# The last slot tile of the gathering joins the fourth chunk in the cell passes of a four-layer graph network kernel

## The diff under test

The gathering has six chunks instead of seven. The last slot tile's two matmuls stand behind the 16 of the fourth chunk (c = 3) and write to other columns: `ps_last`, the free columns 192 to 383 of the bank that the next cell's first visit will use. They have their own wait, on `s_done` (VectorE has read the visit that used that bank two cells before), and their own semaphore step. ScalarE copies `ps_last` behind the fourth chunk's copy. The first visit's last six matmuls (slot tiles 20 to 24 and the spilled rows) stand in a row in chunk 5. The load of the schedule words stands behind chunk 4. The number of semaphore steps per cell stays seven, in another order.

```diff
@@ cell_pass
+            ps_last = [ps_all[0:2 * CAP, at + PARTS * D:at + 2 * PARTS * D] for at in (2048, 2560)]
+            chunks = SLOT_TILES // PICK
+            n_pick = chunks + 1
-            n_pick = -(-SLOT_TILES // PICK)
@@ scalar
-                        for c in range(n_pick):
-                            hold(act, s_gathered, (g0 + r) * n_pick + (c + 1))
-                            of = ps_pick[(r + c) % 2][:, :, 0:PARTS * D]
-                            if c < n_pick - 1:
-                                nc.scalar.copy(picked[r % 2][:, c * PICK:(c + 1) * PICK, :], of).then_inc(s_evicted, 1)
-                            else:
+                        for c in range(chunks):
+                            hold(act, s_gathered, (g0 + r) * n_pick + (c + 1 + (c > 3)))
+                            nc.scalar.copy(picked[r % 2][:, c * PICK:(c + 1) * PICK, :],
+                                           ps_pick[c % 2][:, :, 0:PARTS * D]).then_inc(s_evicted, 1)
+                            if c == 3:
+                                hold(act, s_gathered, (g0 + r) * n_pick + 5)
                                 nc.scalar.copy(picked[r % 2][0:2 * CAP, SLOT_TILES - 1, :],
-                                               of[0:2 * CAP, 0, :]).then_inc(s_evicted, 1)
+                                               ps_last[r % 2]).then_inc(s_evicted, 1)
@@ tensor
+                    def pick_window(k, w, to):
+                        return nc.tensor.matmul(to[w % 4 * CAP:(w % 4 + 1) * CAP, :], gather_hot[k][:, w * CAP:(w + 1) * CAP],
+                                                split[:, w, :, :].rearrange("p i d -> p (i d)"), start=True, stop=True)
                     def gather(it, r, c):
                         k, g = (r + 1) % 2, it * CELL_STEP + (r + 1)
                         if c == 0:
                             hold(pe, s_cell[k], (it * (CELL_STEP // 2) + ((r + 1) // 2 + 1)) * 16)
                         hold(pe, s_evicted, g * n_pick + (c + 1))
-                        for q in range(PICK):
-                            for j in range(4):
-                                w = (c * PICK + q) * 4 + j
-                                if w < WINDOWS:
-                                    last = nc.tensor.matmul(...)
+                        for w in range(c * PICK * 4, (c + 1) * PICK * 4):
+                            last = pick_window(k, w, ps_pick[c % 2][:, w // 4 - c * PICK, 0:PARTS * D])
                         last.then_inc(s_gathered, 1)
+                        if c == 3:
+                            hold(pe, s_done, g + 1)
+                            for w in range(chunks * PICK * 4, WINDOWS):
+                                last = pick_window(k, w, ps_last[k])
+                            last.then_inc(s_gathered, 1)
@@ tensor, body
-                        for c in range(n_pick):
+                        for c in range(chunks):
-                                if c == n_pick - 1:
+                                hold(pe, s_evicted, (g0 + r) * n_pick + (7 if c < 4 else c + 4))
+                                if c == chunks - 1:
                                     hold(pe, s_spilled, g0 + (r + 1))
-                                hold(pe, s_evicted, (g0 + r) * n_pick + (c + 3))
                                 last = segment(ps_first[k], k, 0, picked[k], rows_of,
-                                               range(c * PICK, (c + 1) * PICK if c < n_pick - 1 else SLOTS_OF))
-                            if c == n_pick - 2 and there(it, r, 1):
+                                               range(c * PICK, (c + 1) * PICK if c < chunks - 1 else SLOTS_OF))
+                            if c == chunks - 2 and there(it, r, 1):
                                 following()
```

More of the change, by code:

```diff
@@ L1374, in gather @@
                         hold(pe, s_evicted, g * n_pick + (c + 1))
-                        for q in range(PICK):
-                            for j in range(4):
-                                w = (c * PICK + q) * 4 + j
-                                if w < WINDOWS:
-                                    last = nc.tensor.matmul(
-                                        ps_pick[(r + 1 + c) % 2][j * CAP:(j + 1) * CAP, q, 0:PARTS * D],
-                                        gather_hot[k][:, w * CAP:(w + 1) * CAP],
-                                        split[:, w, :, :].rearrange("p i d -> p (i d)"), start=True, stop=True)
-                        last.then_inc(s_gathered, 1)
+                        for w in range(c * PICK * 4, (c + 1) * PICK * 4):
+                            last = pick_window(k, w, ps_pick[c % 2][:, w // 4 - c * PICK, 0:PARTS * D])
+                        last.then_inc(s_gathered, 1)
+                        if c == 3:
[3 more added lines that the diff above has]
+                            last.then_inc(s_gathered, 1)
                     def body(it, r, words, following):
```

## The computation

```python
msg = h[src]                                              # 200,000 rows of 64 floats
agg = jax.ops.segment_sum(msg, dst, num_segments=n_nodes)
```

## The kernel as it stood

| | |
|---|---|
| median of three runs | 8393.72 us |
| profiled execution, its own time | 8393.79 us |
| profiled execution, span from the first to the last instruction | 8392.1 us |
| busy share of the span: TensorE matmul, VectorE, ScalarE, GpSimd | 57%, 53%, 24%, 40% |
| mean granted TensorE clock | 0.734 |
| first, second, third cell pass, from about to about | 5616 to 6546, 6644 to 7415, 7568 to 8350 us |

### Its profile

The page is one execution under the profiler, slowest core; times in us unless marked ns, Lnnn a source line. Parts: engine busy times, 40 slices in busy tenths (PEclk is TensorE's granted clock), DMA queues, the critical chain, the costliest instruction groups (busy, mean ns, idle before and its releaser), DMA issues. The chain is left out here.

```text
span 8392.1 us, 233180 instructions
## 1 busy us (share of the span) xinstructions
PE 4773.5 (57%) x79177; PEld 3915.3 (47%) x79178; DVE 4437.4 (53%) x12947; ACT 2019.8 (24%) x3234; POOL 3358.8 (40%) x3400
## 2 busy tenths in 40 slices
PE   1222222222444445444545777858877689977897
PEld 1222222222244444444444666645555556664665
DVE  4334343344655544455447888866777413551255
ACT  1111111111311111111110000025433355425543
POOL 5777777777077777777770000001000010001000
PEclk7556655555766666666666788769998799978999
DMA  2222222222033323333221322336543366526654
GB/s 86 59 58 61 59 60 58 58 59 53 17 95 90 90 88 89 90 90 89 88 75 48 92 87 87 91 132 227 197 144 132 124 234 214 188 83 243 227 199 163
DMA packets 310092, 928.23 MB, mean 111 GB/s; under 512 B 85284, under 2 KB 110500, under 8 KB 278425
## 3 DMA queue, kind: packets, MB, share of 16 engines
q1 hardware_dynamic: 175524, 794.74, 27.9%
q0 software_dynamic: 107552, 114.03, 6.1%
q10 hardware_dynamic: 26656, 16.06, 0.6%
HBM read 724.40 MB, written 200.13 MB: 110 GB/s over the span
## 5 line engine op out<-in xcount | busy, mean ns | idle before, releaser
L556 POOL DMA_INDIRECT store<-table,store x3136 | 3137.5, 1000 | 1038.4 <-issue 955.1
L709 PE MATMUL ps_all<-store 128*128 128x65 bf16 (+1 forms) x18816 | 996.3, 233 | 1704.3 <-DVE store L628 1545.2
L709 PEld LDWEIGHTS ps_all<-store 128*128 128x128 bf16 x18816 | 949.0, 124 | 1755.8 <-issue 1755.8
L1227 PE MATMUL ps_all<-store 128*128 128x192 bf16 x13416 | 1482.0, 253 | 208.8 <-issue 82.3
L1297 ACT CAST store<-ps_all 128x768 bf16<-128x768 f32 x1350 | 1076.5, 798 | 1277.1 <-PE ps_all L1379 1206.2
L1227 PEld LDWEIGHTS ps_all<-store 128*128 128x128 bf16 x13416 | 1073.4, 99 | 522.8 <-issue 499.2
L1255 POOL DMA_INDIRECT store<-table_b,spill_row x225 | 213.5, 949 | 2134.6 <-PE ps_all L1379 1973.0
L731 PE MATMUL ps_all<-wide,store 128*128 x9408 | 511.5, 236 | 807.4 <-DVE store L644 807.4
L1323 DVE TENSOR_SCALAR store<-lanes,turned 128x256 bf16<-128x256 bf16 x4446 | 887.0, 281 | 26.9 <-DVE turned L1319 22.5
L731 PEld LDWEIGHTS ps_all<-wide,store 128*128 128x128 bf16 x9408 | 480.9, 127 | 832.9 <-issue 832.5
L628 DVE TENSOR_SCALAR store<-lanes,place_of 128x256 bf16<-128x256 bf16 x3136 | 690.4, 303 | 62.9 <-DVE place_of L624 62.0
(11 more groups left out here) (235 smaller groups left out, 5417.1 us busy)
## 6 DMA issues: line engine op xcount, KB each, us to landing
store<-pairs_d SPq DMA_DIRECT2D x150, 1664.0 KB, 7.0
pairs_d<-store SPq DMA_DIRECT2D x75, 1664.0 KB, 6.2
store<-in_dst_rows SPq DMA_DIRECT2D x196, 512.0 KB
store<-lows_d SPq DMA_DIRECT2D x75, 784.0 KB, 4.9
store<-in_edge_attr SPq DMA_DIRECT2D x196, 256.0 KB, 2.7
store<-table,store POOLq DMA_INDIRECT x3136, 2.4
store<-cells_d SPq DMA_DIRECT2D x114, 392.0 KB, 3.7
turned<-cells_d SPq DMA_DIRECT2D x111, 392.0 KB
```

The source lines that it names most:

```text
L556: nc.gpsimd.indirect_dma_start(rows_f[:, g % SLOTS, j, :], None, table, bass.IndirectOffsetOnAxis(ap=src[:, g * TILES + j:g * TILES + j + ...
L709: last = nc.tensor.matmul(ps_pair[r % 2][:, b * width:(b + 1) * width], onehot[r % 2][b][:, j, :], value[r][:, j, i, 0:width], start=(b == ...
L1227: last = nc.tensor.matmul(to, pairs_hot[k][:, q, half * P:(half + 1) * P], rows[:, q, :] if q < SLOT_TILES else spill, start=(q == 0), sto ...
```

## Forecast, written ahead of the run

The prediction took PE and its queue to bound the later passes, DVE the late first pass. Gains of 80 + 15 + 5 + 5 = 105 us off 8393.8 gave 8288 us, range 8240 to 8347.

## Measured

Faster: a run takes 0.86% less time than it did.

The changed kernel takes 8325.35 us (median of four runs, 8314.83 to 8330.72), the kernel before beside it 8396.99: a ratio of 0.9914, 95% interval 0.9897 to 0.9931, some 72 us less. On another chip, five rounds gave 0.9917 (0.9902 to 0.9931). Predicted were 8288 us and 105 us of gain. The time lies in the range (8240 to 8347), at the upper end of what the forecast alone allowed (8255 to 8325); the gain is a third smaller than the forecast.

A forecast was written before the change was run, and what follows sets the result against it.

The forecast's parts named there:

- Rival A: Last six visit matmuls delay the branch in full, 1.08 us instead of 0.79; 8341 us; chance 0.12.
- Rival B: Clock stays up: some 18 half-clock falls vanish in early later passes, first pass gains 20; 8253 us; chance 0.11.
- rival C: ScalarE doesn't catch up after the small copy; 0.35 us a cell comes back; 8346 us; chance 0.06.
- the 0.5 us of the one-visit cells: Mean saving in 15 early one-visit cells of each later pass, limited by the matrix read; 15 us in all.
- The chain in a PE-bound cell: Fourth gather chunk to what follows the visit: 3.31 us before, 2.64 after, 0.67 saved per cell.
- The join: Two last-tile matmuls and their wait added to the fourth gather chunk; step to its visit chunk 0.49 us, from 0.45.
- the six: Last six visit matmuls in a row, then the branch: 0.79 us, bounds 0.74 and 1.08.
- 60 cells with a second visit, as in the earlier trace rows: 60 of 75 cells in each later pass save 0.67 us each; 80 us over two passes.
- The forecast's 5 us for half-clock falls that go: Fewer gaps before the long one remove a few half-clock falls, 1.4 us each; 5 us taken.
- The first pass: Late part DVE-bound, 0; early part's gain eaten by longer register loads; 5 us gain, bounds -10 and +20.
- Cost 0 for ScalarE and for the new wait: Fifth copy about 0.35 us late but caught up during the load; the `s_done` wait never bites; both cost 0.
- Rival D: Moved register load falls into the matrix transfer in all passes, 1.46 us instead of 0.59; 8430 us; chance 0.05.

The follow-up runs named there:

- Experiment 3: Third visit's matmuls may begin when 13 of 26 matrix tiles are built: on the changed kernel 0.9879, on the kernel before 0.9998.
- Experiment 2: Third and fourth visits' matrix built half as wide where no fourth visit: on the changed kernel 1.0359, on the kernel before 1.0454.
- Experiments 4 and 5: Matrix read back halved for every second later-pass cell: changed kernel 0.9893, kernel before 1.0005; whole read in two transfers, changed kernel: 0.9885, with early third visit 0.9855.
- experiment 1: Changed kernel with the schedule-word load moved from behind visit chunk 4: behind chunk 0 0.9967, behind chunk 5 0.9956 of the kernel before.

## Looking back

### Why the prediction came out as it did

The time fell where the forecast's own range ended (8325), inside the range that was widened to take in rivals A (8341) and B (8253); neither A's mechanism nor C's is what took the missing gain. By the prediction's own sign, "I am wrong if the second and third pass don't each get about 45 us shorter", it was wrong: they got 36.7 and 32.7 us shorter (42.0 and 30.8 in the second profile). The term that failed is the saving of 0.67 us in all of 60 cells; the 0.5 us of the one-visit cells came out smaller as well.

**The chain in a PE-bound cell: right, a little too cautious.** Forecast 0.67, measured 0.78 in the cell shown and 0.72 in the mean of 28. The join cost 0.52 - 0.45 = 0.07 instead of 0.04; the load step was 0.84, as said; gather chunk 5 to the visit took 0.45 instead of 0.52, so the queue needed no lead; the six took 0.72 instead of 0.79, under the lower bound of 0.74. Rival A (1.08 for the six) is refuted.

**"60 cells with a second visit, as in the earlier trace rows": this step failed.** A cell with a third visit has the same chain on PE, but its period was not PE's alone. The earlier trace rows showed DVE at 45% in the late third pass, and I took that for "nothing but PE and its queue sets the pace". A ring through DVE lay 0.14 us or less below PE's 11.3 to 11.5; it left the cells of that run at 11.25 to 11.28 us in the third pass and 11.3 to 11.5 in the second, where PE's own row needs 10.7. 21 cells of each pass got 1.4 and 3.0 us where 14.1 were counted: 24 us of the missing 31. Experiment 3 shows it by its unlike answers in the two kernels: the shortened ring gives 11 to 14 us a pass after the change and nothing before it. Experiment 2 agrees in the cells that its own cost doesn't reach, by 0.4 us each. The slack was to be read in the trace of before: end of the build against start of the third visit, 0.62 us where 0.50 is the least.

**One-visit cells and half clock: the mechanism was named, its size was wrong.** I gave PE 0.35 us before it would meet the read, and 0.5 as the mean gain. The read landed in 7.2 us instead of 7.0, often later (8.9 and 9.3 us among the early ones of the third pass). A miss costs the wait, and more where the half clock follows: in the two profiles of the changed kernel the early cells that waited for the read lasted 0.4 to 1.6 us over their shortest where the clock stayed, and 1.8 to 4.9 over it where it fell. It hit also the two-visit cells that come behind one-visit cells, which the forecast had at the full 0.67. The first 25 cells gained 11.6 and 9.3 instead of 16.2 each: 11.5 us of the missing 31. The forecast's 5 us for half-clock falls that go can't be told from chance: behind the first period, these cells spent 48 and 40 us at the half clock before the change, 39 and 31 after it, and 36 and 48 in the second profile; with two transfers it was 20 to 26. Experiments 4 and 5 show the cause. Rival B named this ("the DMA limit puts a new wait into just those cells") as its own objection, and it held.

**The first pass: right.** 8.2 against 5 us. The long loads came as foretold (59 instead of 26). What they cost isn't isolated: the pass with few of them (experiment 1) was no shorter, but its load stood in a place that costs in itself.

**Cost 0 for ScalarE and for the new wait: right, for ScalarE by another way than I had it.** I had the fifth large copy 0.35 us late, with the load to hide it. It isn't late at all:

```profile
7930.92 0.31 ACT L1301 CAST store<-ps_all 64x192 bf16<-64x192 f32 x1
7931.18 0.80 ACT L1297 CAST store<-ps_all 128x768 bf16<-128x768 f32 x1
```

The small copy takes 0.26 us, start to start, out of the time that ScalarE has to spare between two chunks, and the large one starts at 7931.18, 0.65 behind its gather chunk (7930.53), which is what the large copies have in the late cells before the change too. So rival C had no ground, and experiment 1 agrees: the load elsewhere makes no copy late. The new wait on `s_done` shows no idle time in the cell above (18 matmuls as one row), and no gather matmul of the three passes is marked as waiting for DVE. The Trainium skill, in PSUM — Partial Sum Buffer, section "PSUM bank collisions raise a hardware error", asks for such a guard by bank and quadrant even where the columns are disjoint; here the guard had no price. What would happen without it wasn't tried.

**Rival D (slow loads in all passes)** is refuted by the loads of the third pass, 582 to 604 ns. **C** didn't come.

Of these 24 and 11.5 us some 4 came back, in the cells that gained more than 0.67 and behind the last gathering; that makes the 31 by which the later passes missed their 100. A further 14 us outside the passes made the profiled span's gain 63.

### What to carry to other kernels

Before a cell's saving is multiplied by the cells, each kind of cell needs its second-longest path: look at when the last input of each step was ready, against when the step began. An engine with a busy share of 45% can be 0.14 us or less from setting the pace, if it stands in a ring with the engine that is being made faster; here, starting on the first half of a result opened the ring at no cost that can be seen. A transfer that is issued one step ahead has a margin of the step's own length, so each shortening of the step eats it, and here a miss cost up to 4.9 us where the half clock followed the wait.

### What the runs showed that I had not expected

- Two transfers of 768 and 896 KB issued 0.5 us apart landed 4.6 and 6.5 us behind their issues, where the whole of 1664 KB took 7.2 or 7.3, and 832 KB alone 4.5. The rate in the early third pass went from 244 to 261 GB/s.
- A matmul that waited for the last instruction of VectorE's build began 0.50 to 0.51 us behind its end, cell after cell.
- With 26 more instructions and a branch in each copy of DVE's build the first pass took 336 us more and a cell with a fourth visit 5 to 6.4, as idle time of DVE's queue marked "issue" (up to 10.5 us at once). The cause stays open.
- A bf16 comparison against a lane vector on DVE took 5.18 / 26 = 0.199 us for 256 columns and 4.32 / 26 = 0.166 for 128: half the width saved a sixth.
- A register load that takes 0.59 us took up to 2.48 on PE in the first pass, where the matrix is written out beside it, and never over 0.62 in the later ones, where it is read back.
- An added wait on a semaphore in front of 13 matmuls showed no cost where PE's queue was ahead.
